# A mask written into its banks by ScalarE, moved transfers, two drains and a reordered last norm, in an attention and mixture-of-experts kernel on one core

## The chip, the cores and the metric

The kernel runs on one core of one Trainium2 chip. The metric is the device time of one execution in microseconds; of the kernel before there are three runs, and their median counts. One more execution was recorded by the hardware profiler, and all rows come from it.

The engines are called as the profile calls them: PE is TensorE's matmuls and PEld its weight loads, DVE is VectorE, ACT ScalarE, POOL GpSimd, SP SyncE (here only an issuer of DMAs). A name with a q behind it (POOLq) is that engine's sequencer. L642 is line 642 of the kernel before.

## What is computed

x has 8 batches of 512 rows of 256. Every batch goes through a modulated layer norm, an attention with two branches, a residual, and a second modulated norm. Then every row goes to one of 16 experts.

```
h   = layernorm(x) * (1 + ca) + sa                   # sa, ca, ga, sb, cb, gb = silu(c) @ wmod
Q, K, V = h@wq, h@wk, h@wv                           # 16 heads of 16
local = softmax(mask(Q K^T / 4)) V                   # 64 rows see their own and the previous 64 keys
rem   = softmax(mask(GQ GK^T / 4)) GV @ r_out        # 8 heads of 16, 64 latents, GK and GV are chunk means
x   = x + ga * ((sigmoid(gl) local + sigmoid(gr) rem) @ w_out)
h   = layernorm(x) * (1 + cb) + sb
e   = argmax(h @ gate_w^T); rows of an expert are kept in order up to 320
x   = x + gb * prob_e * (relu(h @ w1[e]) @ w2[e])    # w1 256x1024, w2 1024x256
```

All fp32 products are made of three products of high and low parts, since PE takes rounded operands.

## The kernel before

**The attention block.** A hand-written table of 17 slots (SLOT_JOBS) sets the order of every engine's work. The steps are pro (before batch 0), first (batch 0), mid (batches 1 to 6), last (batch 7) and epi. In step s the slots hold jobs of the next batch (A: transposes T, projections Q, K, GQ, V, latents GK, GV), of this batch (C and L: latent attention R0 to R3, PR, RP, RO, and the output LT of the local attention) and of the batch before (D: OT, WO, router H, LG, LOC). Each engine runs the slots in order and waits on semaphores; three PSUM banks (a ring) carry the jobs' results from PE to ACT or DVE. Beside the jobs, the local attention of batch s goes through one head per slot:

- scores_q (L602 to L616) makes a head's scores with the queries on the partitions, after four matmuls that write the mask (L608). DVE takes the maximum of every row (take_max, L993). The maxima are transposed into mx_t, and SP stores them beside the queries (max_beside_q, L1268: three DMAs for each half of 8 heads), so that the product subtracts them.
- scores_k (L631 to L647) makes the same scores with the keys on the partitions, in one of two banks (S2, head h in bank h % 2). A matmul of the mask against the identity opens the bank (L642, 128x512), eight products add to it (L644). PE waits exp_ready first: ACT must have read the bank's previous head.
- ACT takes the exponential from the bank (L807), and PE weighs the values with it (L659).

SP has one queue of DMA issues. In slot 4 of a step it copies the split queries and keys of the next batch into their stacks (fill_stack, L1278, six DMAs for each m of 0 to 3, waiting for POOL's parts), with max_beside_q of the second half of the heads ahead of m = 3. In slot 8 it shifts the values (L1330, L1331). It also zeroes the experts' rows in memory, in ten parts of 1030 KB (zero_slots, L187): three in pro, four in first and three in batch 1, each lot in slot 8. The second norm's input x1 is loaded again (L1348), with the modulation rows mod_bc (L1351).

POOL makes parts (L1179), does the exponent of the variances (L235), and scatters every batch's normed rows to the experts with 4 indirect DMAs (job_LOC, L1205); its wait at L1203 needs the zeroed rows. POOL is the engine that adds the latent branch (add_latent) in slot 0 for the batch before, after the scatters in its order.

In the epilogue DVE adds the residual of batch 7 (L935, L439), takes the statistics (L217 to L223), POOL raises the variance to the power -1/2 (L235), DVE norms (L229) and modulates (L446, L448), and PE transposes the result for the router (L465).

**The expert block.** It begins after the exit of the attention block (L450), where every engine drains and all wait for each other. For each expert PE transposes 320 gathered rows (transpose_rows, L1467: three tiles of 128, 128 and 64 rows, twice), makes h and y (L1474), and transposes y back (rows_out, L1485 for 128 columns, L1487 for the last 64). POOL gathers the gates with three indirect DMAs (L1644), adds the residual to y (L1656, L1657) and stores the rows of the expert before with three indirect DMAs (L1649). Experts 13 and 14 run as "noload" steps, which load no further weights. After expert 15 POOL adds and stores in three single pieces (L1671, L1649), and the block's exit (L1416) drains again.

## Time and profile before

| | |
|---|---|
| three runs | 817.42, 818.64, 821.68 us; median 818.64 |
| the profiled execution | 814.6 us |
| its span (first to last instruction) | 812.9 us |
| PE busy | 688.8 us, 85% of the span |
| DVE, ACT, POOL busy | 562.5, 342.6, 348.0 us |
| attention block | to 534.1 us |
| expert block | 534.1 to 812.8 us |

The busy share is a mean over stages with different limits. The chain of waits says what an end was waiting for; the list of waits of an engine says how long it stood and which event came last; a timeline gives the order. Matmul ends are modelled, so a matmul's own length is read from the distance of two starts. Idle time on an engine that nobody waits for costs nothing. PEclk is the granted TensorE clock as a part of full speed.

### The profile page before, as it was taken

Reading aid. Unit: us, or ns where it says so; the run is one execution under the profiler, and the core shown is the slowest. Engines: PE = TensorE matmul, PEld = TensorE weight load, DVE = VectorE, ACT = ScalarE, POOL = GpSimd, SP = SyncE. Lnnn points to the kernel's source line nnn. Section 1 sums busy time; section 2 is a strip of 40 time slices with the busy share of each in tenths; the row PEclk is TensorE's granted clock in tenths of the full one; section 3 lists DMA queues with packets and bytes.
Section 4 is the critical chain, followed back from the end, with each engine's and each line's share of the span. In section 5 each row is a group of like instructions: output and inputs, shape, how many; then the busy total and the mean of one; then the engine's idle time right before and its main releaser. Section 6 shows DMA issues by size and latency. Waiting matters only on the chain. (4 is left out here: it accounts for less than half of the span.)

```text
span 812.9 us, 22679 instructions
## 1 busy us (share of the span) xinstructions
PE 688.8 (85%) x9045; PEld 584.3 (72%) x9045; DVE 562.5 (69%) x1545; ACT 342.6 (42%) x722; POOL 348.0 (43%) x354
## 2 busy tenths in 40 slices
PE   4687879889889898999899875249999999999992
PEld 4465657657667677677677654249999999999992
DVE  6837657777978977888869574357667757765751
ACT  3203434344444443444445342046456546645630
POOL 3202014334335435343344343204766765676673
PEclk9858989899999999999999999569999999999996
DMA  8583794855335236144243236165676667566310
GB/s 220 158 186 91 189 189 123 202 150 145 109 127 145 89 126 185 57 141 140 101 119 91 102 131 200 56 205 169 217 216 205 225 200 224 185 225 202 99 61 26
DMA packets 98891, 122.57 MB, mean 151 GB/s; under 512 B 8813, under 2 KB 87752, under 8 KB 98802
## 3 DMA queue, kind: packets, MB, share of 16 engines
q1 hardware_dynamic: 92146, 103.42, 45.1%
q0 software_dynamic: 6656, 17.89, 6.0%
q8 instruction: 65, 1.06, 0.6%
q14 instruction: 24, 0.20, 0.1%
HBM read 64.31 MB, written 28.45 MB: 114 GB/s over the span
## 5 line engine op out<-in xcount | busy, mean ns | idle before, releaser
L807 ACT ACTIVATE p_t<-bank 128x512 f32<-128x512 f32 x128 | 76.4, 598 | 170.5 <-PE bank L644 170.5
L1590 DVE SCALAR_TENSOR_TENSOR h_l<-bank,h_h 128x320 fp32r<-128x320 f32 x128 | 62.6, 489 | 77.0 <-ACT h_h L1551 72.5
L1179 POOL TENSOR_TENSOR parts<-rest,parts 128x512 bf16<-128x512 f32 x32 | 37.2, 1164 | 116.0 <-DVE parts L871 116.0
L993 DVE TENSOR_REDUCE nmx<-bank 128x4 f32<-128x384 f32 x128 | 67.6, 553 | 25.0 <-PE bank L612 24.3
L1474 PE MATMUL bank<-h_h,w_h 128*128 128x320 f32 x256 | 80.7, 315 | 0.8 <-issue 0.4
L1474 PE MATMUL bank<-xt_h,w_h 128*128 128x320 f32 x256 | 79.9, 312 | 1.5 <-DVE xt_l L1585 1.5
L1474 PE MATMUL bank<-xt_h,w_l 128*128 128x320 f32 x256 | 79.7, 311 | 0.0
L1474 PE MATMUL bank<-xt_l,w_h 128*128 128x320 f32 x256 | 79.7, 311 | 0.0
L1474 PE MATMUL bank<-h_l,w_h 128*128 128x320 f32 x256 | 79.1, 309 | 0.0
L1474 PE MATMUL bank<-h_h,w_l 128*128 128x320 f32 x256 | 79.0, 309 | 0.0
L642 PE MATMUL bank<-mask_k,ident_b 128*128 128x512 bf16 x128 | 51.2, 400 | 22.8 <-DMA q_stack_or_weights<-mx_t 17.5
L1551 ACT ACTIVATE h_h<-bank 128x320 fp32r<-128x320 f32 x128 | 56.1, 438 | 30.9 <-PE bank L1474 30.9
L1644 POOL DMA_INDIRECT gb<-mod_rows,gate_row x48 | 60.2, 1254 | 18.5 <-issue 18.5
L644 PEld LDWEIGHTS bank<-q_stack_or_weights,k_stack 99*128 99x128 bf16 x1024 | 49.4, 100 | 20.2 <-issue 4.8
L1191 POOL TENSOR_TENSOR sr<-sr,rstat 128x128 f32<-128x128 f32 (+3 forms) x32 | 23.1, 722 | 93.2 <-DVE rstat L908 93.2
L608 PE MATMUL bank<-mask_q,ident_b 128*32 128x384 bf16 x512 | 47.4, 360 | 18.3 <-DVE nmx L993 15.5
L644 PE MATMUL bank<-q_stack_or_weights,k_stack 99*128 99x64 bf16 x1024 | 53.0, 196 | 2.8 <-issue 2.8
L1649 POOL DMA_INDIRECT out_rows<-y_s,token x48 | 47.4, 987 | 18.6 <-issue 18.6
L1574 DVE TENSOR_TENSOR w_l<-q_stack_or_weights,w_h 128x512 fp32r<-128x512 f32 x64 | 44.0, 692 | 13.1 <-ACT w_h L1536 11.6
L1559 ACT ACTIVATE y_t<-bank 128x320 f32<-128x320 f32 x32 | 14.0, 438 | 86.4 <-PE bank L1474 86.4
L1474 PEld LDWEIGHTS bank<-xt_h,w_h 128*128 128x128 f32 x256 | 48.7, 190 | 1.6 <-DVE xt_l L1585 1.6
L1474 PEld LDWEIGHTS bank<-h_h,w_h 128*128 128x128 f32 x256 | 48.0, 188 | 2.1 <-issue 1.2
(232 smaller groups left out, 1921.9 us busy)
## 6 DMA issues: line engine op xcount, KB each, us to landing
q_stack_or_weights<-in_L_ffn_w SPq DMA_DIRECT2D x32, 1024.0 KB, 7.2
q_stack_or_weights<-parts SPq DMA_DIRECT2D x96, 128.0 KB
k_stack<-parts SPq DMA_DIRECT2D x96, 128.0 KB, 2.4
expert_in<-zero SPq DMA_DIRECT2D x10, 1030.0 KB, 13.0
residual<-expert_in SPq DMA_DIRECT2D x16, 259.0 KB
xin<-in_L_attn_x SPq DMA_DIRECT2D x8, 512.0 KB, 4.0
rows<-in_L_attn_x SPq DMA_DIRECT2D x8, 512.0 KB, 3.7
out_rows<-rows SPq DMA_DIRECT2D x8, 512.0 KB, 3.6
```

The source lines that it names most:

```text
L608: mm(r[QB * a:QB * a + QB, 0:NT * SEEN], ident_b[:, QB * a:QB * a + QB], mask_q[:, :, :], start=True, stop=False, skip_group_check=True)
L642: mm(r[:, :], ident_b[:, :], mask_k[:, :, :], start=True, stop=False, skip_group_check=True)
L644: last = mm(r[:, w * W:(w + 1) * W], k_st[p][:, h * S + w * W:h * S + w * W + 2 * W], q_st[p][:, h, w * W:(w + 1) * W], start=False, stop= ...
L807: nc.scalar.activation(p_t[slot % NPT][:, :], S2[slot % 2][:, :], ACT.Exp).then_inc(exp_ready.sem, 1)
L993: v.tensor_reduce(nmx[:, :, h], S1[n % 2][:, 0:NT * SEEN].rearrange("p (t j) -> p t j", t=NT), AX_X, ALU.max, negate=True).then_inc(s1_fre ...
L1179: g.tensor_tensor(parts[m][:, 2, :], rest[m % 2][:, :], parts[m][:, 1, :], ALU.subtract).then_inc(p3_ready.sem, 1)
L1474: last = mm(dst, l, r, start=(n == 0), stop=(n == len(terms) - 1))
L1551: nc.scalar.activation(h_h[:, m, :], UP[m % NU][:, 0:CAP], ACT.Relu).then_inc(hh_ready.sem, 1)
L1574: v.tensor_tensor(w1_l[p][:, k, c], w1_f[p][:, k, c], w1_h[p][:, k, c].bitcast(F32), ALU.subtract).then_inc(w1_split.sem, 1)
L1590: v.scalar_tensor_tensor(h_l[:, m, :], UP[m % NU][:, 0:CAP], 0.0, h_h[:, m, :].bitcast(F32), ALU.max, ALU.subtract).then_inc(h_split.sem, 1)
L1644: g.indirect_dma_start(gb[p][0:n, i, :], None, mod_d.rearrange("b r d -> (b r) d"), bass.IndirectOffsetOnAxis(gate_row[p][0:n, i:i + 1], 0 ...
L1649: g.indirect_dma_start(out.rearrange("b s d -> (b s) d"), bass.IndirectOffsetOnAxis(token[p][0:SR[i], i:i + 1], 0), y_s[p][0:SR[i], i, :], ...
```

## The change

Five things change in the code.

1. In scores_k the mask's matmul goes, but for the first two heads of batch 0, whose matmul opens the two banks. ACT writes the mask into the bank instead (set_mask, a Copy activation of 128x512), at the end of each slot, behind that slot's jobs on ACT, after its own exponential of the bank's previous head. PE waits for it (s2_masked) where it waited for exp_ready. There are 16 such writes in first, 16 in each of the six mids and 14 in last: 126.
2. POOL drains in slot 0 of last, ahead of add_latent, and in expert 13 behind the stores of expert 12.
3. In the epilogue the statistics of each half follow its residual, and the norm with modulation becomes two passes of four scalar_tensor_tensor: (x - mean) * mod1 ahead of the wait for POOL's power, times rstd plus mod2 behind it.
4. The experts' transposes take 128 rows in the third tile too; DVE clears the 64 rows below it once, in both buffers.
5. On SP, max_beside_q of the second half moves ahead of fill_stack m = 2. Of the zero parts two go in pro, and in first and batch 1 four each, one in each of the slots 7, 9, 11 and 13, each behind a wait for that slot's scores (s2_full).

```diff
-if not (is0(b) and h < 2):
-    pe.wait_ge(exp_ready.sem, exp_ready.at(b, h - 1))
 r = S2[h % 2]
-mm(r[:, :], ident_b[:, :], mask_k[:, :, :], start=True, stop=False, skip_group_check=True)
+if is0(b) and h < 2:
+    mm(r[:, :], ident_b[:, :], mask_k[:, :, :], start=True, stop=False, skip_group_check=True)
+else:
+    pe.wait_ge(s2_masked.sem, s2_masked.at(b, h - 1))
 for w in range(NB):
     last = mm(r[:, w * W:(w + 1) * W], k_st[p][:, h * S + w * W:h * S + w * W + 2 * W],
               q_st[p][:, h, w * W:(w + 1) * W], start=False, stop=(w == NB - 1), skip_group_check=True)
...
+def set_mask(h):
+    nc.scalar.activation(S2[h % 2][:, :], mask_k[:, :, :], ACT.Copy).then_inc(s2_masked.sem, 1)
+def tail(kind, s, c, slot):
+    if kind in ("first", "mid", "last") and slot < (H if kind != "last" else H - 2):
+        act.wait_ge(exp_ready.sem, exp_ready.at(s, slot + 1))
+        set_mask(slot)
...
 if job.kind == "epi":
     add_residual(dve, v, b, j)
+    last_stats(b, j)
...
+def last_stats(b, j):
+    dve.wait_ge(x1_ready.sem, x1_ready.at(b, j + 1))
+    for t in (2 * j, 2 * j + 1):
+        v.bn_stats(ln_raw[:, t, :], x1[:, t, :]).then_inc(ln2_chain.sem, 1)
+    if j == 1:
+        v.memset(ln_ve[:, :], EPS).then_inc(ln2_chain.sem, 1)
+        dve.wait_ge(ln2_chain.sem, ln2_chain.at(b, NT + 1))
+        for t in range(NT):
+            v.bn_aggr(ln_mv[:, t, :], ln_raw[:, t, :]).then_inc(ln2_chain.sem, 1)
+        dve.wait_ge(ln2_chain.sem, ln2_chain.at(b, 2 * NT + 1))
+        v.tensor_tensor(ln_ve[:, :], ln_ve[:, :], ln_mv[:, :, 1], ALU.add).then_inc(var2_ready.sem, 1)
+def last_norm(b):
+    for t in range(NT):
+        v.scalar_tensor_tensor(h2[:, t, :], x1[:, t, :], ln_mv[:, t, 0:1], mod_bc[:, 1, :], ALU.subtract, ALU.mult
+                               ).then_inc(h2s_ready.sem, 1)
+    dve.wait_ge(rstd2_ready.sem, rstd2_ready.at(b, 1))
+    for t in range(NT):
+        dve.wait_ge(h2s_ready.sem, t + 1)
+        last = v.scalar_tensor_tensor(h2[:, t, :], h2[:, t, :], ln_rs[:, t:t + 1], mod_bc[:, 2, :], ALU.mult, ALU.add)
+        if t % 2:
+            last.then_inc(h2_ready.sem, 1)
...
-if slot == NORM2:
+if slot == NORM2 and kind != "epi":
     second_stats(s - 1)
-if slot == NORM2 + 1 and kind != "mid":
+if slot == NORM2 + 1 and kind == "last":
     second_norm(s - 1)
-    if kind == "epi":
-        modulate(dve, v, s - 1)
+if slot == NORM2 + 1 and kind == "epi":
+    last_norm(s - 1)
...
 def head(kind, s, c, slot):
+    if slot == 0 and kind == "last":
+        g.drain()
     if slot == 0 and kind in ("mid", "last", "epi"):
         add_latent(pool, g, s - 1, 1)
...
 for m in range(4):
-    if m == 3 and kind != "pro":
+    if m == 2 and kind != "pro":
         max_beside_q(s, c, 1)
     fill_stack(b, p, m)
...
         if kind == "pro":
             sp.wait_ge(sem("zero_set"), 1)
-            zero_slots(sp, range(3))
-        elif kind == "first":
-            zero_slots(sp, range(3, 7))
-        elif is1(s):
-            zero_slots(sp, range(7, N_ZERO))
+            zero_slots(sp, range(2))
+if slot in (7, 9, 11, 13) and (kind == "first" or is1(s)):
+    sp.wait_ge(s2_full.sem, s2_full.at(s, slot))
+    zero_slots(sp, [2 + 4 * s + (slot - 7) // 2])
...
-if not (isinstance(e, int) and e == 0):
+if isinstance(e, int) and e == 0:
+    pe.wait_ge(lower_blank, 2)
+else:
     pe.wait_ge(xt_split.sem, xt_split.at(e - 1, KD))
 for k in range(KD):
     for i, (s0, n) in enumerate(ST):
-        last = mm(XT[k][:, s0:s0 + n], xg[p][0:n, i, k * P:(k + 1) * P], ident[0:n, 0:n],
+        last = mm(XT[k][:, s0:s0 + P], xg[p][:, i, k * P:(k + 1) * P], ident[:, :],
                   start=True, stop=True, is_transpose=True)
...
+for i in range(2):
+    v.memset(xg[i][SR[2]:P, 2, :], 0.0).then_inc(lower_blank, 1)
...
 gather_gates(e, p)
 if kind != "first":
     rows_out(e - 1, 1 - p)
+if kind == "noload" and p == 1:
+    g.drain()
```

**PE at scores_k, in slots 1 to 2 of a mid step** (bank is the S2 bank there; ident with o is the transpose of the attention's output of the batch before). Before, then after:

```order
L642 MATMUL bank<-mask_k,ident_b 128x512 [waits exp_ready]
L644 MATMUL bank<-q_stack_or_weights,k_stack 128x64 x8
L465 MATMUL bank<-ident,o 128x128 [waits local_done,o_ready]
L465 MATMUL bank<-ident,o 128x128 x3
L465 MATMUL bank<-ident,o 128x128 [waits hT_ready,o_ready]
L465 MATMUL bank<-ident,o 128x128 x3
L608 MATMUL bank<-mask_q,ident_b 32x384 [waits s1_free]
```

```order
L647 MATMUL bank<-q_stack_or_weights,k_stack 128x64 [waits s2_masked]
L647 MATMUL bank<-q_stack_or_weights,k_stack 128x64 x7
L467 MATMUL bank<-ident,o 128x128 [waits local_done,o_ready]
L467 MATMUL bank<-ident,o 128x128 x3
L467 MATMUL bank<-ident,o 128x128 [waits hT_ready,o_ready]
L467 MATMUL bank<-ident,o 128x128 x3
L610 MATMUL bank<-mask_q,ident_b 32x384 [waits s1_free]
```

The matmul of the mask is gone from PE's order, and the first of the eight products carries the wait for ACT's write in place of the wait for the exponential.

**ACT in slots 0 to 2 of a mid step** (p_t is the exponential, hT, d_t and parts are other jobs' evictions). Before, then after:

```order
L807 ACTIVATE p_t<-bank 128x512 [waits s2_full]
L729 ACTIVATE hT<-bank,mod_b 128x512 [waits hbar_ready,hTl_ready,modb_ready,ring_full] x2
L807 ACTIVATE p_t<-bank 128x512 [waits s2_full]
L770 ACTIVATE d_t<-bank 128x2x2x128 [waits ring_full] x2
L807 ACTIVATE p_t<-bank 128x512 [waits s2_full]
L736 ACTIVATE parts<-bank 128x512 [waits stack_in0,ring_full]
```

```order
L818 ACTIVATE p_t<-bank 128x512 [waits s2_full]
L732 ACTIVATE hT<-bank,mod_b 128x512 [waits hbar_ready,hTl_ready,modb_ready,ring_full] x2
L787 ACTIVATE bank<-mask_k 128x512 [waits exp_ready]
L818 ACTIVATE p_t<-bank 128x512 [waits s2_full]
L773 ACTIVATE d_t<-bank 128x2x2x128 [waits ring_full] x2
L787 ACTIVATE bank<-mask_k 128x512 [waits exp_ready]
L818 ACTIVATE p_t<-bank 128x512 [waits s2_full]
L739 ACTIVATE parts<-bank 128x512 [waits stack_in0,ring_full]
```

One write of the mask stands at the end of each slot, behind the slot's evictions, and ahead of the next exponential.

**SP in the first batch** (parts to the stacks is fill_stack, mx_t is max_beside_q, zero is zero_slots). Before, then after:

```order
L1278 DMA q_stack_or_weights<-parts 16x8x512 [waits part3_ready]
L1278 DMA q_stack_or_weights<-parts 16x8x512 x5
L1268 DMA q_stack_or_weights<-mx_t 1x8x512 [waits s1_free]
L1268 DMA q_stack_or_weights<-mx_t 1x8x512 x2
L1278 DMA k_stack<-parts 16x8x512 [waits part3_ready]
L1278 DMA k_stack<-parts 16x8x512 x5
L1330 DMA v_shifted<-v_aligned 64x1088 [waits v_ready,buffers_blanked]
L1331 DMA v_shifted<-v_aligned 64x816
L1334 DMA mod_rows<-rows 64x128 [waits mod_rows_ready]
L187 DMA expert_in<-zero 1280x1x206 x4
```

```order
L1307 DMA q_stack_or_weights<-mx_t 1x8x512 [waits s1_free]
L1307 DMA q_stack_or_weights<-mx_t 1x8x512 x2
L1317 DMA q_stack_or_weights<-parts 16x8x512 [waits part3_ready]
L1317 DMA q_stack_or_weights<-parts 16x8x512 x5
L1317 DMA k_stack<-parts 16x8x512 [waits part3_ready]
L1317 DMA k_stack<-parts 16x8x512 x5
L187 DMA expert_in<-zero 1280x1x206 [waits s2_full]
L1369 DMA v_shifted<-v_aligned 64x1088 [waits v_ready,buffers_blanked]
L1370 DMA v_shifted<-v_aligned 64x816
L1373 DMA mod_rows<-rows 64x128 [waits mod_rows_ready]
L187 DMA expert_in<-zero 1280x1x206 [waits s2_full] x3
```

The three DMAs of mx_t now stand ahead of the six of the second-last fill (m = 2), which they followed; one zero part stands ahead of v_shifted, and three behind mod_rows, each with a wait of its own.

## Rows read from the trace of the kernel before

**Rows 1.** stretches, busy us of PE, PEld, DVE, ACT, POOL; PEclk, DMA, GB/s

```profile
236.00:291.00 55.00, 49.90 (x913) 38.83 (x912) 46.03 (x137) 24.59 (x50) 23.08 (x23) 1.00 0.42 127
...
544.00:781.00 237.00, 236.61 (x1604) 229.46 (x1603) 162.71 (x371) 131.75 (x297) 153.87 (x142) 1.00 0.62 194
```

**Rows 2.** busy us as in Rows 1, inside one batch

```profile
241.00:257.00 16.00, 16.00 (x168) 12.91 (x168) 11.87 (x34) 6.83 (x13) 8.23 (x7) 1.00 0.43 118
257.00:262.00 5.00, 3.54 (x92) 3.02 (x91) 4.89 (x20) 2.01 (x7) 1.01 (x1) 1.00 0.47 126
262.00:284.00 22.00, 19.54 (x397) 14.57 (x397) 20.53 (x67) 10.81 (x21) 10.17 (x12) 1.00 0.31 93
```

**Rows 3.** exits of the two blocks, by line: ns min/median/max, start

```profile
L450 POOLq DRAIN  x1: 2682/2682/2682, 531.3 to 531.3; - x1
...
L1416 POOLq DRAIN  x1: 7894/7894/7894, 804.8 to 804.8; - x1
```

**Rows 4.** PE timeline inside that batch: start us, us, line, [idle, releaser]

```profile
255.10 0.39 PE L642 MATMUL bank<-mask_k,ident_b 128*128 128x512 bf16 x1
255.33 0.40 PE L644 MATMUL bank<-q_stack_or_weights,k_stack 99*128 99x64 bf16 x8
...
261.61 0.39 PE L642 MATMUL bank<-mask_k,ident_b 128*128 128x512 bf16 x1 [1.46 <-DMA q_stack_or_weights<-mx_t]
...
264.50 0.28 PE L520 MATMUL bank<-mask_r,ident_b 128*128 128x256 bf16 x1 [0.51 <-DVE gk_bd L887]
```

**Rows 5.** ScalarE groups, the whole run: busy, mean ns, idle before

```profile
L807 ACT ACTIVATE p_t<-bank 128x512 f32<-128x512 f32 x128 | 76.4, 598 | 170.5 <-PE bank L644 170.5
```

**Rows 6.** SP timeline: issue start us, us of issuing

```profile
254.30 3.84 SPq L1278 DMA_DIRECT2D q_stack_or_weights<-parts  x6
258.19 2.09 SPq L1268 DMA_DIRECT2D q_stack_or_weights<-mx_t  x3
```

**Rows 7.** PE waits, 291 to 347 us: us, times, longest

```profile
PE bank L642 <- DMA q_stack_or_weights<-mx_t: 2.3, 1, 2.3
```

**Rows 8.** busy us as in Rows 1, just behind that wait

```profile
319.00:323.00 4.00, 4.00 (x59) 2.75 (x57) 2.08 (x7) 1.39 (x3) 3.02 (x3) 0.59 0.92 273
```

**Rows 9.** PE waits, 0 to 60 us

```profile
PE bank L642 <- DMA q_stack_or_weights<-mx_t: 2.8, 1, 2.8
```

**Rows 10.** POOL waits, 160 to 190 us

```profile
POOL turn L1203 <- DMA expert_in<-zero: 0.9, 1, 0.9
```

**Rows 11.** timeline of the epilogue: DVE, then PE

```profile
503.67 0.69 DVE L935 TENSOR_TENSOR rows<-bank,mod_bc 128x512 f32<-128x512 f32 x1 [7.07 <-DMA mod_bc<-mod_rows]
...
509.62 1.38 DVE L229 TENSOR_SCALAR rows<-rows,ln_mv,ln_rs 128x256 f32<-128x256 f32 x4 [1.15 <-POOL ln_rs L235]
...
513.72 0.71 PEld L465 LDWEIGHTS bank<-ident,rows 128*128 128x128 f32 x4 [0.62 <-DVE rows L448]
```

**Rows 12.** DVE groups, the whole run: busy, mean ns, idle before

```profile
L1590 DVE SCALAR_TENSOR_TENSOR h_l<-bank,h_h 128x320 fp32r<-128x320 f32 x128 | 62.6, 489 | 77.0 <-ACT h_h L1551 72.5
```

**Rows 13.** POOL timeline, slot 0 of last

```profile
454.77 1.76 POOL L432 TENSOR_TENSOR o<-o,pr_t 128x512 f32<-128x512 f32 x1 [3.96 <-DVE o L927]
```

**Rows 14.** POOL timeline of the last experts

```profile
770.21 0.18 POOL L1642 TENSOR_TENSOR turn<-blank_row 1x1 f32<-1x1 f32 x1 [2.75 <-DVE gate_row L1606]
...
785.89 0.18 POOL L1642 TENSOR_TENSOR turn<-blank_row 1x1 f32<-1x1 f32 x1 [2.50 <-DVE gate_row L1606]
...
799.07 0.18 POOL L1671 TENSOR_TENSOR turn<-blank_row 1x1 f32<-1x1 f32 x1 [2.13 <-DVE y_s L1627]
```

**Rows 15.** the chain that ended last, two expert pieces: start us, us, what

```profile
693.01 0.22 PE bank L1485 x2
...
693.34 0.99 PE bank L1467 x6
```

**Rows 16.** PEld groups by form, 580 to 780 us: busy, mean ns, idle before

```profile
L1467 PEld LDWEIGHTS bank<-ident,xg 64*128 64x128 f32 x26 | 3.5, 136 | 4.4 <-issue 4.4
L1487 PEld LDWEIGHTS bank<-ident,y_t 128*64 128x64 f32 x26 | 2.9, 110 | 0.0
```

More of the change, by code:

```diff
@@ L330, in adaln_moe_kernel @@
             mxp_ready = sig("max_parts_ready", 2)
+            s2_masked = sig("s2_masked", H)
             s2_full, exp_ready, pv_done = sig("s2_full", H), sig("exp_ready", H), sig("pv_done", 4)
@@ L341, in adaln_moe_kernel @@
             h2n_ready, h2_ready, h2t_ready = sig("h2_norm_ready", 2), sig("h2_ready", 2), sig("h2_t_ready", 2)
+            h2s_ready = sig("h2_scaled", NT)
             lg_ready, lge_ready, oh_ready, slot_ready = sig("lg_ready", 1), sig("lg_exp_ready", 1), sig("onehot_ready", 1), sig("slot_ready", 1)
@@ L821, in _ @@
                     steps(Run(act, {"T": job_T, "Q": job_Q, "K": job_K, "GQ": job_GQ, "V": job_V, "PR": job_PR,
-                                    "RP": job_RP, "OT": job_OT, "H": job_H, "LG": job_LG}, head))
+                                    "RP": job_RP, "OT": job_OT, "H": job_H, "LG": job_LG}, head, tail))
                 @block.vector
@@ L1400, in adaln_moe_kernel @@
             last_added = sem("last_rows_added")
+            lower_blank = sem("lower_rows_blanked")
             y_out = [esig(f"y_out{i}", 3, 16) for i in range(2)]
```

## The prediction

> **What bounds the kernel now.** I read the stretches of the span first. In the experts PE is the bound: 236.61 of 237 us busy, at the full clock [rows 1]. A batch of the attention is less plain: 49.90 us of PE and 46.03 of DVE in 55 us, with ACT at 24.59 [rows 1]. So I cut one batch into pieces. From 241 to 257 us PE is busy all 16.00 us and DVE 11.87: here PE is the bound (slots 2 to 6). From 257 to 262 DVE has 4.89 of 5.00, while PE stands; from 262 to 284 DVE has 20.53 of 22.00 and PE 19.54: here DVE is nearly the bound, with 1.47 us free [rows 2]. What is taken from PE counts in full in the first piece and hardly in the others. Last I looked at the two block exits, where every engine waits for POOL's drain: 2.682 us and 7.894 us [rows 3]. No compute lies beside them.
>
> **The mask.** A mask matmul starts 0.23 us ahead of the first product (255.10 to 255.33) [rows 4]. In a mid step 16 go, 3.7 us of PE. Five of them lie in the PE-bound slots 2 to 6: 1.15 us, take 1.1. One counts at the batch's end, 0.2. Of the eight behind 262 us (1.8 us) DVE's 1.47 free us is the most that can come back; I take half, 0.7. On ACT 16 writes are added. No row shows a copy into a bank; the exponential of the same shape takes 0.598 us [rows 5], so 9.6 us on 24.59: 34 of 55, hidden behind PE and DVE in the mean. The write stands behind the slot's other ACT jobs, so PE could wait for it in a slot; that is the slow rival below.
>
> **The transfer of the maxima.** PE waits 1.46 us for mx_t before the ninth head [rows 4]. SP issues mx_t at 258.19, after 3.84 us of issuing the fill ahead of it [rows 6]; moved ahead, it lands 3.8 us earlier and this wait goes. But a little later PE already waits 0.51 us for DVE's gk_bd [rows 4], and DVE is full there [rows 2]. So most of the time goes to that wait: 0.51 + 1.46 + the 0.7 that the masks of three slots bring forward, some 2.7 us in one piece. I take 0.1 as gain. The fill that is passed has POOL's parts as its limit and is needed a batch later.
>
> That longer idle has a price. Behind a 2.3 us wait of the same kind in another batch [rows 7] the granted clock of the next 4 us was 0.59, with PE busy all of it [rows 8], so a part of it ran at 1.2 GHz in place of 2.4; behind the 1.46 us wait the clock stayed at 1.00 [rows 2]. Four us at 0.59 do the work of 2.4, so 1.6 are lost. Part of it lies behind DVE; I take 1.0 for each of the four batches that have no dip now. **Batches 2 to 6:** 5 x (1.1 + 0.2 + 0.7 + 0.1) = 10.5, less 4 = **-6.5**. Bounds: -2 (all five dip at 1.6, nothing from slots 7 to 14 is kept) and -14 (no dip, all of DVE's free time).
>
> **Prologue and first two batches.** In the prologue PE waits 2.8 us for mx_t behind three zero parts [rows 9]; with two this goes. Masks and the moved mx_t give batches 0 and 1 some us more each. But the zero parts stay ten: now the first batch has four and batch 1 three, and behind those POOL already waits 0.9 us for the last part before its first scatter [rows 10]. With four in batch 1 that wait grows, and add_latent of batch 0 and so PE's slot 1 stand behind those scatters in POOL's order. I take the prologue's 2.8 and half a us: **-3.3**, bounds -1 (all beyond is held back by the parts, and some of it) and -8 (they are spread well enough to hold up nothing: 2.8 + 2.5 for each batch).
>
> **Last and epilogue.** In last 14 masks go, but DVE's epilogue waits 7.07 us for mod_bc [rows 11], a load behind batch 6's scatters: what is won in last's second half is lost there. Five masks of PE-bound slots: **-1.1** (0 to -3). In the epilogue DVE idles 1.15 us for POOL's power, then norms (1.38 us, four of 0.345) and modulates until PE's second transposes at 513.72 [rows 11], 4.1 us behind 509.62. The new operation runs in the experts at 489 ns for 320 columns [rows 12]: 0.39 for 256, against the norm's 0.345. So four take 1.4 to 1.6. The first pass begins where the idle did, 508.47, and ends at 509.9 to 510.1; the second ends at 511.3 to 511.7, and PE starts behind it: **-2.0** (-1.4, should the waits between the passes show, to -2.4).
>
> **The drains.** After 32 indirect DMAs the drain took 2.682 us, after 96 it took 7.894 [rows 3]: 81.4 ns each (5.212 / 64), plus 0.08. If a drain pays for those since the last one, one in last after 24 leaves 8 for the exit: 0.73 us, **-1.95**. It costs 2.0 us itself in slot 0, where POOL waits 3.96 us for DVE [rows 13]: hidden; without that cover 2.0. The drain in expert 13 covers 42 gathers and 39 stores, 6.7 us from 767.5 on; 15 are left, 1.3 us, -6.6 at the end. POOL idles 2.75 us there [rows 14], so its next gathers start 4.0 us late. It has 2.50 us idle before expert 15's gates and 2.13 before its last pieces [rows 14], 0.6 more than it needs. But those gates wait for a residual load that waits for the late additions, so some of the 2.50 is not free: loss 0 to 1.5, take 0.3. **-6.3**.
>
> **The transposes.** Six take 0.99 us in the chain, two of 128 columns for y 0.22 [rows 15]: at 0.11 each six would take 0.66, 0.33 less. The weight loads agree: the 26 of 64 rows have 4.4 us of idle ahead of them, 0.17 each, two per expert [rows 16]. Fifteen experts at 0.33, and some 0.4 in the first, at the low clock: **-5.4** (-4.5 to -6). DVE's two clears lie ahead of the gathered rows.
>
> The Trainium skill (TensorEngine Tiling (Array Packing), Key Properties) says that a change of tiling mode drains TensorE. The idle ahead of the 64-row loads agrees with it, the 0.0 ahead of the 64-column loads of L1487 doesn't [rows 16]. By that rule the way out of the 64-row form would drain too, four drains per expert in place of two, and at 0.17 each the sum here would be -10.8 and the time 787. The chain's 0.99 us has no room for more than 0.33 [rows 15], so I give it no chance of its own.
>
> **Sum:** -6.5 - 3.3 - 1.1 - 2.0 - 1.95 - 6.3 - 5.4 = -26.6 on the profiled 814.6: 788.0. The median of the runs stands 4.0 above that execution. Taking the same share off it, 818.64 x (788.0 / 814.6) = 791.9. I say **792**.
>
> **Rivals.**
> *No clock dips, or better zero parts.* Batch 2 to 6 give -10.5 to -14, or the first stretch -8: 783 to 788. For it: the dips follow only some waits in this trace. Chance 0.2.
> *The attention keeps nothing.* DVE takes over, dips and zero parts eat the masks and the prologue's wait. Left are epilogue, drains, transposes, -15.7: 803. For it: DVE's 20.53 of 22.00 [rows 2], and four zero parts. Against: 16.00 of 16.00 on PE. Chance 0.13.
> *The drain's price does not reset,* or the mid drain pushes the last pieces back. The exits stay as now, -18.4: 800. For: two rows [rows 3] alone can't tell a count since the last drain from one since the start. Against: with 32 and 96 they give one price from nought on, 84 and 82 ns; with 32 and 128 they would give 84 and 62. Chance 0.13.
> *Slower: PE waits for the mask.* The write stands behind ACT's evictions of the slot, which wait for ring banks that PE fills; a head's scores then wait for a job that had nothing to do with them. With 126 heads, 26.6 / 126 = 0.21 us of added wait per head takes the whole gain, and from 0.24 on it is slower by over 0.5%. If the write itself stood in PE's way (0.598 [rows 5]) less the 0.23 of the matmul, that is 0.37 per head, 47 us: 839. For: nothing but ACT's place in the order hides the write. Against: ACT at 24.59 of 55 [rows 1], and two banks, so that a write has about a slot's time. Chance 0.04.
> *It doesn't do what it says:* should the products overwrite what ACT wrote in place of adding to it, the values change and the time doesn't; no chance apart.
>
> **How the numbers follow.** Forecast 0.5, rivals as above. Low 780: no dips (4 more) and -8 in place of -3.3 together are -35.3, 783; last, epilogue and transposes at their bounds are 3 more. High 804: the attention keeps nothing. A measurement of this kernel can tell about 0.5% (4.1 us) from no change: slower only in the waiting rival, 0.03; within, 0.04; faster 0.93.
>
> **What the profile will show.** No L642 but two; 126 writes of 0.6 us on ACT; PE's waits for s2_masked few. PE's longest wait in a mid step for gk_bd, about 2.7 us, and PEclk under 1.00 behind it. No wait for mx_t in the prologue; POOL longer than 0.9 us at L1203. Exits of 0.7 and 1.3 us; transposes of 0.66 us in the chain. Wrong if the mids lose 4 us or more each, if PE waits on ACT in most slots, or if the exits stay at 2.7 and 7.9.

## The result, and the profile after

Four runs of the changed kernel took 792.22 to 795.29 us, median 793.75; four of the kernel before, beside them, 818.03 in the median. The ratio is 0.9707, 95% interval 0.9652 to 0.9763. Forecast were 792 on a range of 780 to 804. The profiled execution took 793.61 us, with a span of 791.9; the one of before had 812.9. So the traces differ by 21.0 us, where the sum of the terms was 26.6. Some terms missed, and not all on the same side; this section shows where.

**The exits** are the simplest part. The lines of the two block exits, of after (they answer to [rows 3]), and of the two new drains:

```profile
L452 POOLq DRAIN  x1: 707/707/707, 521.3 to 521.3; - x1
```

```profile
L1455 POOLq DRAIN  x1: 1273/1273/1273, 790.4 to 790.4; - x1
```

```profile
L1247 POOLq DRAIN  x1: 7347/7347/7347, 440.0 to 440.0; - x1
```

```profile
L1711 POOLq DRAIN  x1: 9377/9377/9377, 750.9 to 750.9; - x1
```

The exits take 0.71 and 1.27 us in place of 2.68 and 7.89. A drain's line begins while the DMAs ahead of it still run, so the two new ones are read from POOL's timeline (start, us, idle and releaser in brackets):

```profile
442.56 0.98 POOL L1242 DMA_INDIRECT expert_in<-rows,slot_i  x1 [0.30 <-issue]
447.55 1.71 POOL L434 TENSOR_TENSOR o<-o,pr_t 128x512 f32<-128x512 f32 x1 [4.01 <-DVE o L938]
...
752.67 0.92 POOL L1692 DMA_INDIRECT out_rows<-y_s,token  x1 [0.30 <-issue]
760.37 2.65 POOL L1685 TENSOR_TENSOR turn<-blank_row 1x1 f32<-1x1 f32 x1 [6.78 <-issue]
...
784.70 0.18 POOL L1716 TENSOR_TENSOR turn<-blank_row 1x1 f32<-1x1 f32 x1 [1.30 <-DVE y_s L1668]
```

The drain in the experts ends at 760.27 (750.89 + 9.38), 6.7 us behind the last store's end, as forecast; POOL still waits 1.30 us before the last pieces (2.13 in [rows 14]), so nothing was pushed back. The drain in slot 0 ends at 447.39, 3.85 us behind the last scatter's end where 2.0 was forecast, just as its cover ends: DVE's result comes at 447.41.

**The experts.** PE's weight loads and matmuls around the transposes, from the timeline of one expert:

```profile
570.13 0.82 PE L1508 MATMUL bank<-ident,xg 128*128 128x128 f32 x6
570.39 0.48 DVE L1631 SCALAR_TENSOR_TENSOR h_l<-bank,h_h 128x320 fp32r<-128x320 f32 x1
...
571.00 0.19 PEld L1515 LDWEIGHTS bank<-h_h,w_h 128*128 128x128 f32 x1 [0.29 <-issue]
571.00 0.41 PE L1515 MATMUL bank<-h_h,w_h 128*128 128x320 f32 x1
```

The product behind the transposes needs the last h_l, which DVE finishes at 570.87; it starts at 571.00, and its weight load has stood 0.29 us. In the kernel before there was no wait at this place. The weight loads of the transposes themselves have lost theirs (from 565 to 765 us; answers to [rows 16]):

```profile
L1508 PEld LDWEIGHTS bank<-ident,xg 128*128 128x128 f32 x78 | 8.9, 141 | 0.0
...
L1528 PEld LDWEIGHTS bank<-ident,y_t 128*64 128x64 f32 x26 | 2.9, 111 | 0.0
```

**The attention.** One mid step and two pieces of it (columns as in [rows 1]; the first row answers to its first row):

```profile
229.00:283.90 54.90, 47.77 (x894) 37.96 (x893) 45.61 (x135) 32.15 (x65) 22.79 (x22) 0.97 0.42 124
254.00:258.00 4.00, 1.34 (x12) 0.94 (x9) 3.50 (x8) 1.25 (x3) 3.14 (x3) 0.87 0.57 154
258.00:262.00 4.00, 4.00 (x62) 2.89 (x61) 2.93 (x8) 1.99 (x4) 1.95 (x3) 0.71 0.97 275
```

PE works less (47.77 against 49.90 us in about the same time), ACT more (32.15 against 24.59), and the step is as long as before. PE's two longest waits of the same step, before and after:

```profile
PE bank L608 <- DVE nmx L993: 1.6, 3, 0.8
PE bank L642 <- DMA q_stack_or_weights<-mx_t: 1.5, 1, 1.5
```

```profile
PE bank L610 <- DVE nmx L1030: 2.7, 5, 1.0
PE bank L522 <- DVE gk_bd L898: 2.7, 1, 2.7
```

Both of after are waits for DVE: for the maxima of scores_q (nmx) and for gk_bd. The timeline of PE there (answers to [rows 4]), and of DVE behind it:

```profile
253.81 0.40 PE L647 MATMUL bank<-q_stack_or_weights,k_stack 99*128 99x64 bf16 x8
256.87 0.38 PE L522 MATMUL bank<-mask_r,ident_b 128*128 128x256 bf16 x1 [2.66 <-DVE gk_bd L898]
257.04 1.06 PE L523 MATMUL bank<-gk_bd,gq_t 128*128 128x256 f32 x2
```

```profile
256.14 0.68 DVE L898 SCALAR_TENSOR_TENSOR gk_bd<-bank,head_rows 128x512 f32<-128x512 f32 x1
...
258.14 0.42 DVE L910 TENSOR_REDUCE rstat<-bank 128x8 f32<-128x256 f32 x1 [0.61 <-PE bank L523]
...
259.77 0.56 DVE L1030 TENSOR_REDUCE nmx<-bank 128x4 f32<-128x384 f32 x1 [0.74 <-PE bank L614]
```

No wait for mx_t is left in this step. In its place PE stands 2.66 us for gk_bd, the granted clock falls, the two products of L523 span 1.06 us where in other executions the same pair takes 0.60, and DVE waits for them: 0.61 and 0.74 us.

In the first batches the zero parts show. POOL's list of waits from 150 to 186 us (answers to [rows 10]) and PE's from 160 to 185:

```profile
POOL turn L1240 <- DMA expert_in<-zero: 9.6, 1, 9.6
```

```profile
PE bank L467 <- POOL o L434: 4.5, 1, 4.5
```

**In the epilogue** DVE's and PE's timeline (answers to [rows 11]):

```profile
495.79 0.69 DVE L946 TENSOR_TENSOR rows<-bank,mod_bc 128x512 f32<-128x512 f32 x1 [6.89 <-DMA mod_bc<-mod_rows]
...
500.66 1.67 DVE L975 SCALAR_TENSOR_TENSOR rows<-rows,ln_mv,mod_bc 128x256 f32<-128x256 f32 x4
500.82 1.22 POOL L235 TENSOR_TENSOR ln_rs<-ln_ve,neg_half 128x4 f32<-128x4 f32 x1 [10.80 <-DVE ln_ve L970]
502.24 1.67 DVE L980 SCALAR_TENSOR_TENSOR rows<-rows,ln_rs,mod_bc 128x256 f32<-128x256 f32 x4
503.17 1.57 PEld L467 LDWEIGHTS bank<-ident,rows 128*128 128x128 f32 x8 [8.37 <-DVE rows L980]
```

The first pass lies beside POOL's power. Before, PE's last weight load there ended at 514.43, 10.76 us behind DVE's 503.67; now it ends at 504.74, 8.95 us behind 495.79: 1.8 less.

### The profile page after: what moved, and what is told of

Its sections match the earlier page's. It is cut to its first block and busy times, and to the rows that moved or that the text cites. A ratio compares the mean times of both kernels' runs of the same rounds, so it can differ in the third digit from the quotient of the medians.

```text
span 791.9 us, 22559 instructions
## 1 busy us (share of the span) xinstructions
PE 665.6 (84%) x8919; PEld 576.8 (73%) x8919; DVE 560.4 (71%) x1547; ACT 405.1 (51%) x848; POOL 347.5 (44%) x354
## 5 line engine op out<-in xcount | busy, mean ns | idle before, releaser
L818 ACT ACTIVATE p_t<-bank 128x512 f32<-128x512 f32 x128 | 76.4, 597 | 88.0 <-PE bank L647 86.1
L787 ACT ACTIVATE bank<-mask_k 128x512 f32<-128x512 bf16 x126 | 76.0, 603 | 0.7
L610 PE MATMUL bank<-mask_q,ident_b 128*32 128x384 bf16 x512 | 49.2, 371 | 25.9 <-DVE nmx L1030 20.9
L614 PEld LDWEIGHTS bank<-k_stack,q_stack_or_weights 96*32 96x32 bf16 x2048 | 42.5, 105 | 20.8 <-issue 15.1
L614 PE MATMUL bank<-k_stack,q_stack_or_weights 96*32 96x96 bf16 x2048 | 50.1, 221 | 4.6 <-issue 4.5
```

The costliest lines, as they stand in the source:

```text
L610: mm(r[QB * a:QB * a + QB, 0:NT * SEEN], ident_b[:, QB * a:QB * a + QB], mask_q[:, :, :], start=True, stop=False, skip_group_check=True)
L614: last = mm(r[QB * a:QB * a + QB, t * SEEN:(t + 1) * SEEN], q_st[p][0:KS_ROWS, h, w * QB:(w + 1) * QB], k_st[p][0:KS_ROWS, h * S + w * QB: ...
L787: nc.scalar.activation(S2[h % 2][:, :], mask_k[:, :, :], ACT.Copy).then_inc(s2_masked.sem, 1)
L818: nc.scalar.activation(p_t[slot % NPT][:, :], S2[slot % 2][:, :], ACT.Exp).then_inc(exp_ready.sem, 1)
```

## The experiments

All ratios are to runs of the kernel before on the same chip. The length of a batch is the distance between the first exponentials of two heads numbered 0 (L807, after: L818), in one profiled execution of each kernel:

| us | start of batch 0 | 0 | 1 | 2 | 3 | 4 | 5 | 6 |
|---|---|---|---|---|---|---|---|---|
| before | 59.8 | 60.5 | 60.6 | 54.8 | 54.8 | 56.1 | 54.8 | 53.5 |
| drains alone | 60.1 | 60.7 | 58.6 | 54.6 | 54.6 | 54.4 | 54.6 | 53.8 |
| transposes alone | 59.9 | 61.1 | 57.8 | 55.2 | 54.5 | 54.4 | 54.8 | 53.6 |
| mask alone | 59.9 | 61.1 | 56.9 | 54.5 | 55.1 | 54.1 | 55.0 | 54.3 |
| after | 56.6 | 60.0 | 54.8 | 57.6 | 54.9 | 54.5 | 55.6 | 53.4 |
| after, again | 56.4 | 58.6 | 55.4 | 56.6 | 55.0 | 54.4 | 55.6 | 53.4 |
| after, mask on PE | 55.0 | 58.3 | 58.8 | 55.8 | 54.9 | 54.3 | 54.5 | 53.5 |
| zero parts forward | 55.0 | 60.9 | 53.6 | 54.4 | 55.1 | 55.4 | 54.2 | 53.4 |
| the same, busy wait | 56.6 | 58.5 | 53.8 | 54.0 | 53.6 | 53.1 | 53.9 | 52.1 |

The rows of drains alone and transposes alone have the attention of before, up to the last step's slot 0, and yet reach batch 7 3.5 and 3.7 us earlier than the trace that the prediction was read from. Batches 0 and 1 (in which the DMA engines are busy 0.68 and 0.59 of the time, against 0.42 in batch 3) and batch 4 (whose granted clock was 0.97 in the trace of before and 1.00 in these two) vary that much from one execution to another. A difference of 2 us there says nothing by itself.

**1. The drains alone.**

```diff
+if slot == 0 and kind == "last":
+    g.drain()
...
+if kind == "noload" and p == 1:
+    g.drain()
```

> The kernel before with the two POOL drains and nothing else. Theory (a drain pays about 81 ns for each indirect DMA since the last drain): the exits take about 0.7 and 1.3 us in place of 2.68 and 7.89, the drain in expert 13 ends before the last pieces need POOL; 8.2 us less than before, about 810. Rival (the price counts from the program's start, or the drain in the experts pushes the last pieces back): exits as before, or the same time given back at the last stores; 816 to 819.

Median 804.3 (802.98 to 808.27), ratio 0.9888 (0.9809 to 0.9967). Its exits and its drain in the experts:

```profile
L450 POOLq DRAIN  x1: 707/707/707, 529.4 to 529.4; - x1
```

```profile
L1670 POOLq DRAIN  x1: 9377/9377/9377, 762.0 to 762.0; - x1
```

The last exit is again 1.273 us. So a drain pays for the DMAs since the drain before it: 8 and 15 give 0.71 and 1.27, about 80 ns each. The rival is out.

**2. The transposes alone.**

```diff
-last = mm(XT[k][:, s0:s0 + n], xg[p][0:n, i, k * P:(k + 1) * P], ident[0:n, 0:n],
+last = mm(XT[k][:, s0:s0 + P], xg[p][:, i, k * P:(k + 1) * P], ident[:, :],
...
```

> The kernel before with the experts' third transpose tile widened to 128 rows and nothing else. As forecast (0.33 us for each of 15 experts and 0.4 in the first): 5.4 us less, 813. Theory from the trace after (the transposes also covered PE's wait for the last h_l, of which 0.11 us comes into view): the cadence of an expert goes from 15.92 to 15.71, 3.1 us less, 815.5.

Median 807.06 (803.88 to 816.05), ratio 0.9896 (0.9800 to 0.9992), too wide to tell 3 us from 5. The trace tells: the chain between two experts (start, us, what; answers to [rows 15]) is

```profile
702.79 0.66 PE bank L1470 x6
703.45 0.06 issue
703.50 14.34 PE bank L1477 x96
...
718.49 0.66 PE bank L1470 x6
```

The six transposes take the 0.66 us that were forecast, but 0.06 of wait and 0.07 of slower first product follow (14.34; it was 14.27 before), and the cadence is 15.71 us, where it was 15.92. The cadence is read as the distance of two experts' first transposes. From the first transposes to those of expert 15 the gain is 3.4 us; 0.5 of it lies in the first expert, whose length varies from 11.5 to 13.1 us between the traces of experiments 1 and 2.

**3. The mask alone.**

```diff
-if not (is0(b) and h < 2):
-    pe.wait_ge(exp_ready.sem, exp_ready.at(b, h - 1))
...
-mm(r[:, :], ident_b[:, :], mask_k[:, :, :], start=True, stop=False, skip_group_check=True)
...
+    pe.wait_ge(s2_masked.sem, s2_masked.at(b, h - 1))
...
+        act.wait_ge(exp_ready.sem, exp_ready.at(s, slot + 1))
+        set_mask(slot)
```

> The kernel before with the mask written by ACT and nothing else. As forecast for the masks alone: 2.0 us for each of the batches 2 to 6 and 2 to 3 more for the others, 12 less, 806. Theory from the trace after (in a mid step DVE and the transfer of the maxima set the time, so what PE saves in slots 2 to 6 becomes a longer wait for mx_t, with the lower clock behind it): 1 to 4 less, 815 to 818. Slower rival (PE waits for ACT's write): over 820, with waits of PE for s2_masked in most slots.

Median 815.08 (811.81 to 818.03, 10 runs), ratio 1.0048 (1.0014 to 1.0082): no gain. A small loss isn't shown either, as the median lies only 1.0 us above that of the runs beside it (814.09), which spread over 18 us. PE's longest waits in batch 4:

```profile
PE bank L609 <- DVE nmx L1003: 2.8, 5, 1.0
PE bank L646 <- DMA q_stack_or_weights<-mx_t: 2.1, 1, 2.1
```

PE waits for ACT's write in none of the batches 2 to 6. Its mask time has become waits for DVE's maxima (1.6 us in 3 waits before) and for mx_t (11.8 us in the five batches, 9.1 before), and the granted clock is 0.94 to 0.97 in all five, where before only batch 4 was under 1.00.

**4. The moved maxima alone.**

```diff
-if m == 3 and kind != "pro":
+if m == 2 and kind != "pro":
```

> The kernel before with the three DMAs of mx_t ahead of the fill m = 2 and nothing else (the zero parts stay). Theory (what is won at mx_t is waited at gk_bd, DVE being full): batches 2 to 6 change by 0 to -0.3 us each, PE waits about 2.0 us for gk_bd in a mid step and no more for mx_t; batches 0 and 1, which have no such limit at once, give 2 to 4; 815 in all. Rival (the wait simply goes): 1.3 to 2.4 us less in each of seven batches, 806.

Median 813.06 (810.18 to 818.57, 10 runs), ratio 0.9982 (0.9945 to 1.0020): no change. PE's longest waits in batch 4:

```profile
PE bank L520 <- DVE gk_bd L887: 2.0, 1, 2.0
PE bank L608 <- DVE nmx L993: 1.6, 3, 0.8
```

The wait has moved to gk_bd, as the theory said. Batches 0 and 1 did not give the 2 to 4 us.

**5 and 6. The changed kernel again, and with its mask back on PE.**

> The changed kernel once more, beside the next three on the same chip: a ratio of 0.970 to the kernel before, as measured, for both theories.

Median 791.39, ratio 0.9727 (0.9679 to 0.9775).

```diff
+if not (is0(b) and h < 2):
+    pe.wait_ge(exp_ready.sem, exp_ready.at(b, h - 1))
...
-    pe.wait_ge(s2_masked.sem, s2_masked.at(b, h - 1))
+mm(r[:, :], ident_b[:, :], mask_k[:, :, :], start=True, stop=False, skip_group_check=True)
...
```

ACT's writes (set_mask) are taken out with it.

> The changed kernel with the mask put back on PE as a matmul. As forecast for the masks: 12 us more than the changed kernel, 806. Theory from the trace after (the mids of the changed kernel are no shorter than before, so the masks bring nothing there): 0 to 3 more, 794 to 797, with PE's wait for gk_bd shorter by about 0.7 to 1.1 us than the 2.7 of the changed kernel.

Median 794.31 (792.00 to 795.99), ratio 0.9755 (0.9711 to 0.9800). The intervals overlap: the 126 masks are worth 2.9 us or nothing here. Batch 3 and PE's first waits in it:

```profile
228.00:282.80 54.80, 49.60 (x910) 38.57 (x909) 45.69 (x136) 24.30 (x49) 22.76 (x23) 1.00 0.42 127
```

```profile
PE bank L521 <- DVE gk_bd L888: 2.0, 1, 2.0
PE bank L609 <- DVE nmx L1020: 1.6, 3, 0.8
```

With the matmuls PE waits 2.0 us for gk_bd and the clock stays at 1.00 in batches 2 to 6; without them it waits 2.7 and the clock of batch 3 falls. The batch is equally long.

**7. Work for PE in the wait, at the wrong place.**

```diff
 r = bank(job)
 pe.wait_ge(gq_ready.sem, gq_ready.at(b, 1))
+n = seen_latents(t)
+if t == 1:
+    for i in range(14):
+        mm(r[:, 0:LH * n], ident_b[:, :], bc(mask_r[:, t, 0:n].unsqueeze(1), [P, LH, n]), start=True, stop=True)
 pe.wait_ge(gk_ready.sem, gk_ready.at(b, 2))
```

> The changed kernel with 14 extra products of the latent mask into PE's own ring bank ahead of the wait for gk_bd (about 1.5 to 2 us of work that the next product overwrites), so that PE is busy where it stood 2.7 us. If the low clock behind that wait costs batches 2 to 6 the 1.0 us each of the forecast or more: 4 to 8 us less than the changed kernel, 786 to 790, granted clock 1.00 in the mids. Rival (DVE sets the pace there, the low clock is hidden): 793 to 794, though the clock is 1.00.

Median 798.85 (795.44 to 799.29), ratio 0.9806 (0.9763 to 0.9849): slower than the changed kernel, and neither theory's number. PE's timeline says why:

```profile
258.86 1.70 PE L523 MATMUL bank<-mask_r,ident_b 128*128 128x256 bf16 x14 [2.66 <-DVE gk_bd L901]
```

The products stand behind the wait: the job needs the ring bank that GK had, and DVE frees it with gk_bd. I had taken it for a wait for the value. In batches 3 to 5, whose granted clock was 1.00, these 1.5 us and the low clock cost the same (55.0, 54.6 and 54.7 us). They also run in the first and the last step, where PE waits for nothing there. What else the 7 us are isn't settled: its trace is 4 us longer than that of the changed kernel beside it, most of it in batch 1 (59.1 against 55.4).

**8. DVE's gates out of the way.**

```diff
-if slot == GATES and kind in ("pro", "first", "mid"):
+if slot == 15 and kind in ("pro", "first", "mid"):
     gate_quotients(s + 1, 1 - c)
-    if kind == "mid":
-        second_norm(s - 1)
+if slot == GATES and kind == "mid":
+    second_norm(s - 1)
```

> The changed kernel with DVE's gate quotients (an addition and a reciprocal, 1.17 us) moved from slot 8, ahead of gk_bd, to slot 15. Theory (DVE is the bound in slots 7 to 14 and its order sets PE's wait for gk_bd): the wait goes from 2.7 to 1.5 us, the clock stays up, each mid is 1.2 to 2 us shorter; 7 to 10 less, 784 to 787. Rival (PE or the waits of the ring set the pace): under 2 us less, 792 to 794.

Median 798.7 (795.41 to 799.61), ratio 0.9795 (0.9745 to 0.9844): slower, each run above each of the changed kernel. DVE's timeline ahead of gk_bd:

```profile
257.18 0.16 DVE L223 TENSOR_TENSOR ln_ve<-ln_ve,ln_mv 128x4 f32<-128x4 f32 x1
258.46 2.24 DVE L229 TENSOR_SCALAR rows<-rows,ln_mv,ln_rs 128x256 f32<-128x256 f32 x4 [1.12 <-POOL ln_rs L235]
260.63 0.68 DVE L898 SCALAR_TENSOR_TENSOR gk_bd<-bank,head_rows 128x512 f32<-128x512 f32 x1
```

The norm ahead of gk_bd waits for POOL's power, and the gates had filled just that wait. PE's wait for gk_bd stayed at 2.7 us, and the mids were no shorter (54.7, 54.7 and 55.6 us in batches 3 to 5). Nor were they longer: of the 6.9 us by which the trace exceeds that of experiment 5, 4.4 fell into batch 2 and 1.3 into batch 1. In batch 2 the granted clock was 0.92, where it was 0.97 in experiment 5; what brought that about is open. So both my reasons for the mids' pace were too simple: DVE was busy, but what it was busy with there was not what held gk_bd back.

**9. The zero parts as before.**

```diff
-        zero_slots(sp, range(2))
-if slot in (7, 9, 11, 13) and (kind == "first" or is1(s)):
...
+        zero_slots(sp, range(3))
+    elif kind == "first":
+        zero_slots(sp, range(3, 7))
+    elif is1(s):
+        zero_slots(sp, range(7, N_ZERO))
```

> The changed kernel with the zero parts as before (three in the prologue, four in slot 8 of the first step, three in slot 8 of batch 1). Theory: PE's 2.8 us wait in the prologue and 2 to 3 us before batch 1 come back, POOL's wait of 9.6 us for the last part and PE's 4.5 us wait for add_latent in batch 2 go; 1 to 4 us more than the changed kernel, 795 to 798. Rival (the new order costs as much in batch 1 as it saves before): 793 to 794 or less.

Median 795.88 (793.47 to 799.79), ratio 0.9794 (0.9740 to 0.9849): 2.1 and 4.5 us above the two medians of the changed kernel (793.75 and 791.39), with intervals that overlap. PE's wait in the prologue is back at 3.1 us, POOL's wait for the last part is 4.1 in place of 9.6. What the new order wins first it mostly gives back in batch 2: batch 2 starts at 176.1 us here, 4.7 and 5.7 later than in the two traces of the changed kernel, but takes 53.2 us where it took 57.6 and 56.6.

This trace also shows what a fall of the clock costs, since from batch 2 on its code is that of the changed kernel. Its batches 2 and 6:

```profile
176.05:229.29 53.24, 46.08 (x894) 36.90 (x893) 45.50 (x135) 32.15 (x65) 22.77 (x22) 1.00 0.46 138
395.19:447.19 52.00, 46.03 (x892) 36.75 (x890) 42.21 (x121) 32.15 (x66) 21.77 (x21) 1.00 0.41 121
```

Batch 6 took 53.4 us in both traces of the changed kernel, at a clock of 0.97, and takes 52.0 here at 1.00. PE's waits for gk_bd are the same there (1.6 us each), and so they are in batches 2 to 5: 2.66 us, with the clock falling behind the wait in batches 3 to 5 and not in 2. So the fall doesn't follow the wait every time.

**10. Two parts more in the prologue.**

```diff
 max_beside_q(s + 1, 1 - c, 0)
+if kind == "pro":
+    zero_slots(sp, range(2, 4))
...
-if slot in (7, 9, 11, 13) and (kind == "first" or is1(s)):
+if (slot in (7, 9, 11, 13) and kind == "first") or (slot in (7, 9) and is1(s)):
...
```

> The changed kernel with two of batch 1's four zero parts issued in the prologue, behind the first mx_t, where the DMA engines stand idle before the first fill. Theory: the last part lands before POOL's first scatter, POOL's wait of 9.6 us and PE's of 4.5 us for add_latent go; 3 to 4.5 us less than the changed kernel, 789 to 791. Rival (something else is late there, or the first step's fills are held up by the parts): 793 to 796.

Median 787.58 (786.43 to 790.20), ratio 0.9680 (0.9628 to 0.9732): each run is below each of the changed kernel, though the intervals overlap. POOL's list of waits has no zero part any more; what is left at that place is

```profile
POOL turn L1240 <- DVE slot_i L1025: 0.6, 1, 0.6
```

and batch 2 takes 54.4 us, as the other mids do, where it took 57.6 and 56.6. So the late parts cost the changed kernel 2 to 3 us in the trace.

**11. Both moves,** the edits of experiments 8 and 10 together.

> The changed kernel with both: two zero parts moved to the prologue, and the gate quotients moved to slot 15. If each is worth what its theory says, the sum: 10 to 14 us less than the changed kernel, 780 to 784. If they overlap: no better than the better of the two.

Median 792.46 (789.85 to 795.05), ratio 0.9747 (0.9695 to 0.9799): 4.9 us above experiment 10, so the two moves don't add up, and the gates cost here too (experiment 8: 4.9 and 7.3 above the two medians of the changed kernel).

**12. Work in the wait, at the right place,** on top of experiment 10.

```diff
+if t == 1 and job.kind == "mid":
+    pe.wait_ge(s1_free.sem, s1_free.at(b, 18))
+    for i in range(9):
+        mm(S1[0][:, :], ident_b[:, :], mask_k[:, :, :], start=True, stop=True, skip_group_check=True)
 r = bank(job)
```

> The kernel with two zero parts moved to the prologue (787.6), and in each mid step nine extra products of 128x512 into an idle bank, which PE makes while it waits for the ring bank that gk_bd frees (2.0 of the 2.7 us; whatever they write is overwritten by the bank's next opening product). The products of the earlier run stood behind that wait, for the bank has to be free first, and so filled nothing. If the low clock behind the wait costs the mids what DVE's two waits behind it show (0.53 and 0.74 us, for products at half speed): the clock stays at 1.00, these two waits go, the mids are 0.9 to 1.3 us shorter, 781 to 784 in all. Rival (DVE or POOL set the mids' pace anyhow): clock 1.00, mids of 54 to 55 as before, 786 to 789.

Median 781.17 (778.36 to 784.44), ratio 0.9591 (0.9549 to 0.9634): the fastest version, faster than both kernels. Batch 3 and PE's timeline in it:

```profile
222.90:276.50 53.60, 48.16 (x902) 37.71 (x903) 45.49 (x135) 32.16 (x65) 22.80 (x22) 1.00 0.41 120
```

```profile
248.21 1.89 PE L521 MATMUL bank<-mask_k,ident_b 128*128 128x512 bf16 x8
250.81 0.28 PE L526 MATMUL bank<-mask_r,ident_b 128*128 128x256 bf16 x1 [0.72 <-DVE gk_bd L902]
250.93 0.60 PE L527 MATMUL bank<-gk_bd,gq_t 128*128 128x256 f32 x2
```

(One of the nine products is missing from that group.) gk_bd comes no earlier, but PE goes into it busy, the clock stays, the pair of products behind it spans 0.60 us in place of 1.06, and batches 2 to 6 take 266.8 us together where experiment 10 took 272.5: 1.1 us each on the mean. All that differs in the code is useless work, so the gain is that of the clock. In those batches the granted clock fell six times in the trace of experiment 10, four of them behind this wait, and twice in this one, neither of them there: 5.7 us for four falls, 1.4 each, as in batch 6 of experiment 9, which had no useless work.

## Why the prediction was right, and where it was not

The range held the time, and 792 is 1.75 us off. That is better than the steps deserve, and in good part luck: the profiled execution of before lay 4.0 us under its median and that of after 0.1 under its own, and two misses have opposite signs. By the traces, in the order of the program,

| | forecast | measured in the trace |
|---|---|---|
| prologue, batches 0 and 1 (start of batch 2) | -3.3 | -9.6 |
| batches 2 to 6 | -6.5 | +2.1 |
| last | -1.1 | -0.4 |
| epilogue, to the exit's drain | -2.0 | -2.1 |
| exit of the attention | -1.95 | -1.98 |
| experts, with the first gather | -5.4 | -2.3 |
| end and last exit | -6.3 | -6.7 |
| sum | -26.6 | -21.0 |

(Measured: the difference of the two traces at the start of batch 2 is 171.4 - 181.0; at the start of batch 7 -7.5; at DVE's first residual of the epilogue -7.9; at the start of the exit's drain -10.0; behind it -12.0; at the transposes of expert 15 -14.3; at the end -21.0.)

**The drains: right in mechanism and size,** the exits to 0.03 us, the last pieces not pushed back. The cover of the drain in slot 0 was forecast with 2 us to spare and had none: DVE's result came 0.02 us behind its end, and in experiments 5 and 10 0.1 and 0.2 us ahead of it. What made that drain take 3.85 us (3.3 to 5.1 behind the last scatter in the other runs) is not settled; that DVE is busy there and idle at the exits is only a guess.

**The epilogue: right in mechanism and sum.** The operation took 1.67 us for four, a little above the upper bound of 1.6, and gave 1.8 to PE's transposes and 2.1 to the exit.

**The transposes: the term was mis-sized,** -5.4, by the step "0.33 less" for each expert. The 0.33 is in the chain, but PE's next product had another wait under the same transposes: the last h_l, of which 0.12 us came into view. Measured is 0.21 per expert. I had priced the row and not asked what is late next. As for the rule of the Trainium skill (TensorEngine Tiling (Array Packing), Key Properties) that a change of tiling mode drains TensorE: the idle went with the 64-row loads, two for each expert and not four, and the 64-column loads still have 0.0; the row priced it right and the rule for both ways would not have. The first expert's transposes gave nothing; their start is set by the gather's landing, which came 0.5 us later behind the exit than before.

**The mask and batches 2 to 6: the step that failed.** Five masks in slots 2 to 6, one at the end, 0.7 us behind DVE and 0.1 for mx_t made 2.1 us a batch, 10.5 in all. Undoing the mask (experiment 6) shows 2.9 us or nothing for all 126, and the mask alone (experiment 3) no gain. PE's bound in slots 2 to 6 was real, but the time won there is waited for DVE: in batch 3 PE's waits for mx_t and gk_bd together went from 2.0 to 2.7 us and those for DVE's maxima from 1.6 to 2.7. What is left where the clock does not fall is some 1.3 us a batch and not 2.1: a batch takes 53.1 to 53.6 us (batches 3 and 4 of experiment 12, batch 2 of experiment 9), against 54.4 to 54.8 in the traces of before and of experiment 1. That is about 6 to 7 us in place of 10.5.

Of the two things forecast about the wait for gk_bd, its length was right (2.7 forecast, 2.66 measured in batches 2 to 5, 1.6 in 6), and the price of the clock was a little low (1.0 forecast, 1.4 for a fall by experiment 12). The number of falls was too low as well: four were forecast on top of that of batch 4, five in all, and the trace has six, one behind this wait in each of batches 3 to 6, one more in batch 5, and one in batch 2 behind its wait for add_latent (the pair behind gk_bd has its full speed there, 0.60 us). Batch 2 alone lost 2.9 us, which belong to the zero parts; batches 3 to 6 together gained 0.7, and that only because batch 4 of before was 1.3 us longer than its neighbours. The bound of -2 does not follow from its own terms either: 5 x (1.1 + 0.2) less 5 x 1.6 is a loss of 1.5. The rival "the attention keeps nothing" holds for these five batches, for the three reasons it named: DVE, the dips and, in batch 2, the zero parts.

**The zero parts: right in mechanism, wrong in size.** POOL's wait grew from 0.9 to 9.6 us, and PE's slot 1 of batch 2 waited 4.5 us behind it, as forecast. (The add_latent that stands behind those scatters is that of batch 1, in slot 0 of batch 2, and not that of batch 0.) But the loss fell into batch 2, and ahead of it the prologue gave 3.2 and batches 0 and 1 another 6.5: -9.6, beyond the bound of -8. With the loss, at the start of batch 3, it is -6.7. Not all of it is the change's, as the same code before came 1.5 and 2.1 us earlier there in experiments 1 and 2; how the rest divides between the masks, the moved maxima and the spread parts stays open, as alone the first two gave nothing in all.

**The traces' own scatter** made up for a part: the kernel before ran from 804.9 to 822.9 us in the runs beside the experiments, the changed one from 791.3 to 795.3. The medians of before lay at 812.8 to 818.0, those of the changed kernel at 791.4 and 793.8: 21 to 24 us, where 26.6 were forecast.

**The slower rival** did not come: PE's list of waits in the mid steps has no wait for ACT's write; in last there are three, 1.7 us together. Whether they are why last gave 0.4 us and not 1.1 is not shown.

## What to carry to other kernels

Price a saving at the engine that waits next, not at the one that saves: here 126 matmuls left a full PE, and waits for DVE, with the low clock behind them, took nearly all of it back; 0.33 us left each expert's chain, and a wait that had lain under it took a third. A wait that replaces several short ones can cost more than it looks, when PE comes out of it at the low clock; keeping PE busy through it with work that is thrown away was worth 1.1 us a batch on the mean of five. And when a wait is named by a value, look for whether it is the value or the bank that is waited for, and what stands ahead of it on its own engine, before moving anything.

## What was not expected of the hardware

A POOL drain's price counts from the drain before it, at about 80 ns for each indirect DMA (0.707 us after 8, 1.273 after 15, 2.682 after 32, 7.894 after 96), so it can be paid early under other work; I had thought this likely, but not that the numbers repeat to the nanosecond between kernels. The drain among the attention's work took nearly twice that. And PE's useless products made the kernel faster: 54 more matmuls of 0.23 us, and 5.7 us less in five batches.
